# Four tiles of v projected inside the feed-forward attention, sine products on GpSimd, v's weights loaded first and kept

**Profiler page.** One profiled execution on the slowest core, in us unless ns is written; L12 is line 12 of the kernel. 1 busy time (PEld: TensorE's weight loads), 2 busy tenths in 40 slices (PEclk: granted clock), 3 DMA queues, 4 the chain that ended last, 5 costly groups with the idle time before them and its releaser, 6 DMA issues.

```text
span 1806.5 us, 51960 instructions; the slowest of 8 cores (1795.0 to 1806.5 us)
## 1 busy us (share of the span) xinstructions
PE 1560.6 (86%) x21068; PEld 1045.3 (58%) x21068; DVE 1174.4 (65%) x2613; ACT 1228.3 (68%) x1532; POOL 453.5 (25%) x600
## 2 busy tenths in 40 slices
PE   5787789998899998787849777999889999969786
PEld 1265544445777887365525555444477888846554
DVE  6456678875667777466656467788756777767122
ACT  1159865557889996159931998555598899821996
POOL 2101100003347777101120010000132677750000
PEclk9899999998999999899969999999999999989998
DMA  9614833238122221415863365323541222150122
GB/s 227 111 32 93 119 65 88 79 92 190 32 43 43 49 43 35 74 49 156 169 135 80 69 124 93 77 83 87 153 91 37 43 50 43 32 83 12 44 81 90
DMA packets 261468, 148.95 MB, mean 82 GB/s; under 512 B 229924, under 2 KB 230964, under 8 KB 261240
## 3 DMA queue, kind: packets, MB, share of 16 engines
q1 hardware_dynamic: 230502, 71.61, 20.8%
q0 software_dynamic: 29632, 73.74, 17.0%
q10 hardware_dynamic: 1106, 0.28, 0.1%
HBM read 78.67 MB, written 33.62 MB: 62 GB/s over the span
## 4 chain that ended last, share of the span: by engine, by line
PE 57%; ACT 26%; DMA 7%; DVE 4%; issue 4%; POOL 2%; POOLq 0%; DVEq 0%
PE ps L622 18%; PE ps L714 12%; ACT reg_a L838 10%; ACT scr L838 7%; PE ps L691 7%; PE ps L670 5%; PE ps L516 3%; PE ps L513 3%; ACT pt L838 3%; PE ps L529 3%; ACT scr L916 3%; DMA big_b<-qk_strm 2%; DMA y<-x_res 2%; ACT qk_strm L916 1%; DMA wselg<-ffn_wq,sel_rows 1%
## 5 line engine op out<-in xcount | busy, mean ns | idle before, releaser
L916 ACT ACTIVATE scr<-ps 128x1024 bf16<-128x1024 f32 x364 | 354.6, 1034 | 47.8 <-PE ps L691 47.2
L568 PE MATMUL ps<-qk_strm 64*128 64x128 bf16 x4096 | 195.7, 220 | 86.8 <-ACT reg_a L838 37.8
L838 ACT ACTIVATE reg_a<-ps 128x1024 bf16<-128x1024 f32 x256 | 237.3, 1130 | 4.1 <-PE ps L568 4.0
L714 PE MATMUL ps<-big_b,scr 128*128 128x129 bf16 x2912 | 225.2, 222 | 12.2 <-DVE zstrip L1239 8.2
L622 PE MATMUL ps<-big_b,reg_a 128*128 128x512 bf16 x1024 | 228.2, 381 | 3.2 <-DVE zstrip L1098 3.2
L568 PEld LDWEIGHTS ps<-qk_strm 64*128 64x128 bf16 x4096 | 124.0, 95 | 151.4 <-issue 140.8
L714 PEld LDWEIGHTS ps<-big_b,scr 128*128 128x128 bf16 x2912 | 176.3, 98 | 37.7 <-issue 19.0
L916 ACT ACTIVATE qk_strm<-ps 128x1024 bf16<-128x1024 f32 x180 | 180.1, 1037 | 17.1 <-PE ps L691 16.7
L622 PEld LDWEIGHTS ps<-big_b,reg_a 128*128 128x128 bf16 x1024 | 100.4, 98 | 125.7 <-issue 6.3
L838 ACT ACTIVATE scr<-ps 128x1024 bf16<-128x1024 f32 x172 | 168.2, 1112 | 5.3 <-PE ps L568 5.3
L1480 POOL TENSOR_TENSOR scr<-scr,tri_bf 128x256 bf16<-128x256 bf16 x172 | 116.7, 682 | 164.7 <-ACT scr L916 164.5
(11 more groups left out here) (171 smaller groups left out, 2754.9 us busy)
## 6 DMA issues: line engine op xcount, KB each, us to landing
x_res<-x POOLq DMA_DIRECT2D x32, 512.0 KB, 10.8
y<-x_res POOLq DMA_DIRECT2D x32, 512.0 KB, 3.9
vhat_d<-vprod SPq DMA_DIRECT2D x32, 258.0 KB, 3.0
zstrip<-attn_wvT POOLq DMA_DIRECT2D x16, 512.0 KB, 3.9
qhat_d<-zstrip SPq DMA_DIRECT2D x32, 256.0 KB, 2.0
big_b<-vhat_d POOLq DMA_DIRECT2D x4, 1032.0 KB, 7.7
big_b<-attn_wqT POOLq DMA_DIRECT2D x16, 256.0 KB, 5.3
big_b<-attn_wkT POOLq DMA_DIRECT2D x16, 256.0 KB, 4.9
```

What stands on the lines that cost most here:

```text
L568: i = t.matmul(pw[:, hi * 512 + j * 128:hi * 512 + (j + 1) * 128], k.ksel[hi * 64:(hi + 1) * 64, hp * S + kt * 128:hp * S + (kt + 1) * 128 ...
L714: i = t.matmul(k.pb[m % 2][:, hi * 129:(hi + 1) * 129], k.p_core[n % 6][:, c0:c0 + 128], k.values(kt)[:, p * 129:(p + 1) * 129], start=(kt ...
L838: s.activation(out=k.p_ffn[ci][n % 6], in_=ffn_buffer(k, "scores", n), func=AF.Exp, scale=0.125)._wait_ge(k.fs, FFN_GROUPS * f + n + 1).th ...
L916: s.activation(out=k.p_core[n % 6], in_=core_buffer(k, "scores", n), func=AF.Exp, scale=0.125)._wait_ge(k.cs, CORE_GROUPS * b + n + 1).the ...
```

**Old kernel.**

| what | value |
|---|---|
| median of 3 runs | 1808.83 us (1806.79 to 1977.3) |
| the profiled execution's own time | 1808.33 us |
| its span in the trace, slowest core | 1806.5 us |
| busy over the span | PE 1560.6, ACT 1228.3, DVE 1174.4, POOL 453.5 us |
| first feed-forward attention, first batch (116.4 to 248.4 us) | 132.0 us: PE 100.74, DVE 78.25, ACT 120.03, POOL 12.30 busy |
| the same, second batch (997 to 1125 us) | 128.0 us: PE 98.97, DVE 78.52, ACT 119.90, POOL 12.42 |
| projection of q, k, v, first batch (248.4 to 416 us) | 167.6 us: PE 167.34, DVE 137.00, ACT 84.68, POOL 2.41 |
| the same, second batch (1125 to 1294 us) | 169.0 us: PE 168.68, DVE 136.71, ACT 84.71, POOL 2.42 |

**Computes.**

```python
x = x + 0.5 * ffn(layernorm(x))     # ffn: 4 of 16 heads chosen by a router, dense softmax attention, Wo
x = x + attn(layernorm(x))
x = x + 0.5 * ffn(layernorm(x))

def attn(x):                        # 8 heads of 2 x 64
    q = rotary(rmsnorm(x @ Wq.T)); k = rotary(rmsnorm(x @ Wk.T)); v = x @ Wv.T
    a = softmax(causal(q @ k.T / 8))
    out = (a[:, :, 0] - lam * a[:, :, 1]) @ v
    return (layernorm(out) * (1 - LAMBDA_INIT)) @ Wproj.T
# rotary: [x1*c + x2*s, -x1*s + x2*c]
```

**Change tried.** Tiles 0 to 3 of v are projected in quarters (256 columns each) between groups of the feed-forward attention, each through a buffer of the score ring, with VectorE emptying it. v's weights load ahead of q's and k's; in the first batch VectorE sums and GpSimd centres them. The q and k strips wait for a fixed group of the exponentials. In the first batch's projection stage the bf16 weights are written to DRAM, and the second batch loads them from there. The sine products of rotary go from VectorE to GpSimd.

```diff
+V_TILES = 4
+VALUES = 4 * V_TILES
+VALUE_NS = [n for u in range(5, NT) for n in ((8 * u + 4,) if u % 2 else (8 * u + 4, 8 * u + 6))]
+QKV_UNITS = [(tt, w) for tt in range(NT) for w in range(3) if w < 2 or tt >= V_TILES]
+def ffn_ring(ci):
...
+        if ci == 0 and n in VALUE_AT:
+            ring.append(("value", VALUE_AT[n]))
...
+def pe_ffn_value(t, k, f, e):
+    b, (tt, quarter) = f // 2, divmod(e, 4)
+    ffn_released(t, k, f, FFN_AT[0]["value", e])
...
+    for fc in range(NC):
+        m = t.matmul(ffn_buffer(k, f, "value", e)[:, 0:256], k.reg_a[:, fc * S + tt * 128:fc * S + (tt + 1) * 128],
+                     k.wselg[:, fc * D + quarter * 256:fc * D + (quarter + 1) * 256], start=(fc == 0), stop=(fc == NC - 1))
+    m.then_inc(k.fi, 1)
...
 def dve_ffn_attn: norm_after
         dve_ln_stats(v, k, c, L, i)
+        evict_value(8 * (i + 2) + 4)
         if i >= 2:
             dve_ln_apply(v, k, c, L, i - 2)
+        evict_value(8 * (i + 2) + 6)
...
+    sum_at = [(0, 1, 2), (3, 4, 5), (6, 7)] if f == 0 else []
...
 def dve_attn_qkv
             v.tensor_tensor(halves(temps[2 + w]), halves(temps[w]), cosb, ALU.mult)._wait_ge(
                 k.ap_norm, n + w + 1).then_inc(*c.on(k.ap_cos))
-            v.tensor_tensor(halves(temps[4 + w]), halves(temps[w])[:, :, ::-1, :], sinb, ALU.mult).then_inc(*c.on(k.ap_sin))
...
+def pool_sines(g, k, c, b, tt):
+    n = 32 * b + 2 * tt
+    halves = lambda a: a.rearrange("p (h e d) -> p h e d", e=2, d=32)
+    if n:
+        g.wait_ge(k.ap_rope, n)
+    for w in range(2):
+        sinb = k.sinb_bf[:, tt * 32:(tt + 1) * 32][:, None, None, :].broadcast_to([128, 16, 2, 32])
+        g.tensor_tensor(halves(k.pt[:, w * 1024:(w + 1) * 1024]), halves(k.vstrips[:, w * 1024:(w + 1) * 1024])[:, :, ::-1, :],
+                        sinb, ALU.mult)._wait_ge(k.ap_norm, n + w + 1).then_inc(*c.on(k.ap_sin))
...
 def pool_ffn
-        strips = [(c, name) for c in range(NC) for name in ("attn_wqT", "attn_wkT", "attn_wvT")]
...
+        if b:
+            for ch in range(NC):
+                g.dma_start(out=k.wselg[:, ch * D:(ch + 1) * D], in_=chunk(k.wqkv_d[2], ch)).then_inc(k.d_aw[2], 16)
+        else:
+            for ch in range(NC):
+                if ch >= 4:
+                    pool_centre_values(g, k, c, ch - 4)
+                    g.wait_ge(k.wv, ch - 3)
+                g.dma_start(out=k.wv_strips[ch % 4], in_=chunk(w["attn_wvT"], ch)).then_inc(k.d_wv[ch % 4], 16)
...
+        for j in range(2 * NC):
+            i, ch = j // NC, j % NC
+            g.wait_ge(k.fe, FFN_GROUPS * f + STRIPS_FROM + STRIP_GROUPS * j)
+            src = k.wqkv_d[i] if b else w[("attn_wqT", "attn_wkT")[i]]
+            g.dma_start(out=slot[i][:, ch * D:(ch + 1) * D], in_=chunk(src, ch)).then_inc(k.d_aw[i], 16)
...
 def pool_attn
+    for tt in range(NT - 1):
+        pool_sines(g, k, c, b, tt)
+        if b == 0 and tt in (2, 5, 8):
+            pool_keep_weights(g, k, tt // 3)
     g.wait_ge(k.ap, 32 * b + 31)
...
+    pool_sines(g, k, c, b, NT - 1)
     for n in range(CORE_GROUPS):
```

More of the change, by code:

```diff
@@ L91, in __init__ @@
         self.khat_d = nc.dram_tensor("khat_d", [S, D], BF16, kind="Internal").ap()
+        self.wqkv_d = [nc.dram_tensor(f"w{n}_d", [D, D], BF16, kind="Internal").ap() for n in "qkv"]
         self.vhat_d = nc.dram_tensor("vhat_d", [S, NH * 129], BF16, kind="Internal").ap()
@@ L170, in __init__ @@
         self.v_rows = (self.vprod, self.vprod2)
+        self.v_inside = [self.zstrip[:, 1536 + 1032 * i:2568 + 1032 * i] for i in range(2)]
         self.ln_slots = (self.vprod2[:, 0:D], self.vprod[:, 0:D])
@@ L182, in __init__ @@
         self.z_tiles = [self.zstrip[:, i * 1024:(i + 1) * 1024] for i in range(4)]
-        self.wv_strip = zf[:, 1024:2048]
-        self.wv_mean = self.zst[:, 260:268]
+        self.wv_strips = [self.big_b.bitcast(F32)[:, (4 + i) * D:(5 + i) * D] for i in range(4)]
+        self.wv_means = [self.zst[:, 8 * i:8 * i + 8] for i in range(NC)]
         self.z_turned = [self.qk_strm[:, 6144 + i * 1024:7168 + i * 1024] for i in range(2)]
@@ L206, in __init__ @@
         self.d_wo = a("d_wo")
-        self.d_aw = [a(f"d_aw{i}") for i in range(2)]
-        self.d_wv = a("d_wv")
+        self.d_aw = [a(f"d_aw{n}") for n in "qkv"]
+        self.d_wv, self.d_kept = self.d_early, a("d_kept")
         self.d_qk = [a(f"d_qk{i}") for i in range(4)]
@@ L226, in __init__ @@
         self.route = {}
-        for n in ("diag", "row", "nmx", "soft", "hot", "idx", "rows", "ds", "ge", "sum", "hotg", "hotb", "cols", "gb",
+        for n in ("diag", "row", "nmx", "soft", "hot", "idx", "rows", "ds", "ge", "sum", "hotg", "cols", "gb",
                   "gbv", "crow", "crow_ev", "bias"):
@@ L232, in __init__ @@
         self.fq, self.fq_ev, self.vinit, self.fv, self.fv_ev = a("fq"), a("fq_ev"), a("vinit"), a("fv"), a("fv_ev")
+        self.fi, self.fi_ev = a("fi"), a("fi_ev")
+        self.d_vi = self.d_first[4:6]
         self.fs, self.fe, self.fa, self.ff, self.fo, self.fr = a("fs"), a("fe"), a("fa"), a("ff"), a("fo"), a("fr")
@@ L236, in __init__ @@
         self.ap_norm, self.ap_cos, self.ap_sin, self.ap_rope = a("ap_norm"), a("ap_cos"), a("ap_sin"), a("ap_rope")
-        self.wv = a("wv")
+        self.wv, self.wv_sum = a("wv"), a("wv_sum")
         self.av, self.av_ones, self.av_ev = a("av"), a("av_ones"), a("av_ev")
@@ L351 @@
 CORE_AT = {e: i for i, e in enumerate(CORE_RING)}
[L356 to L362, removed]
+V_TILES = 4
+V_LATER = NT - V_TILES
+VALUES = 4 * V_TILES
+VALUE_NS = [n for u in range(5, NT) for n in ((8 * u + 4,) if u % 2 else (8 * u + 4, 8 * u + 6))]
+VALUE_AT = {n: e for e, n in enumerate(VALUE_NS)}
+QKV_UNITS = [(tt, w) for tt in range(NT) for w in range(3) if w < 2 or tt >= V_TILES]
+QKV_AT = {unit: i for i, unit in enumerate(QKV_UNITS)}
+def ffn_ring(ci):
+    ring = [("scores", 0), ("scores", 1), ("scores", 2)]
+    for n in range(0, FFN_GROUPS, 2):
+        ring += [("scores", m) for m in (n + 3, n + 4) if m < FFN_GROUPS]
+        if n % 8 == 2 and n > 16:
+            ring.append(("out", n // 8 - 2))
+        if ci == 0 and n in VALUE_AT:
+            ring.append(("value", VALUE_AT[n]))
+    ring += [("unused", i) for i in range(-len(ring) % 3 + 1 if len(ring) % 3 != 1 else 0)]
+    return ring + [("out", NT - 2), ("out", NT - 1)]
+FFN_RING = [ffn_ring(ci) for ci in range(2)]
+FFN_AT = [{e: i for i, e in enumerate(ring)} for ring in FFN_RING]
 EARLY_FROM = 12
@@ L378, in rstd_count, with ffn_buffer @@
     return sum(len(g) for g in LN_GROUPS[:L]) + sum(lo <= tt for lo, hi in LN_GROUPS[L])
-def ffn_buffer(k, kind, n):
-    return k.psc[FFN_AT[kind, n] % 3]
+def ffn_buffer(k, f, kind, n):
+    return k.psc[FFN_AT[f % 2][kind, n] % 3]
 def z_uses(f, i):
@@ L542, in ffn_released @@
         return
-    kind, n = FFN_RING[at - 3]
-    t.wait_ge(*((k.fe, FFN_GROUPS * f + n + 1) if kind == "scores" else (k.fr, 16 * f + n + 1)))
+    kind, n = FFN_RING[f % 2][at - 3]
+    if kind == "scores":
+        t.wait_ge(k.fe, FFN_GROUPS * f + n + 1)
+    elif kind == "out":
+        t.wait_ge(k.fr, 16 * f + n + 1)
+    elif kind == "value":
+        t.wait_ge(k.fi_ev, VALUES * (f // 2) + n + 1)
+    else:
+        ffn_released(t, k, f, at - 3)
 def pe_ffn_out(t, k, f, i):
-    ffn_released(t, k, f, FFN_AT["out", i])
+    ffn_released(t, k, f, FFN_AT[f % 2]["out", i])
     t.wait_ge(k.d_zf[i % 3], 16 * z_uses(f, i))
-    ob = ffn_buffer(k, "out", i)
+    ob = ffn_buffer(k, f, "out", i)
     for half in range(2):
@@ L556, in pe_ffn_out @@
     m.then_inc(k.fo, 1)
+def pe_ffn_value(t, k, f, e):
+    b, (tt, quarter) = f // 2, divmod(e, 4)
+    ffn_released(t, k, f, FFN_AT[0]["value", e])
+    if e == 0:
+        values_weighted(t, k, b)
+    if quarter == 0:
+        t.wait_ge(*ln_landed(k, 3 * b + 1, tt))
+    for fc in range(NC):
+        m = t.matmul(ffn_buffer(k, f, "value", e)[:, 0:256], k.reg_a[:, fc * S + tt * 128:fc * S + (tt + 1) * 128],
+                     k.wselg[:, fc * D + quarter * 256:fc * D + (quarter + 1) * 256], start=(fc == 0), stop=(fc == NC - 1))
+    m.then_inc(k.fi, 1)
 def pe_ffn_attn(t, k, f):
@@ L563, in scores @@
         blocks = group_blocks(FFN_BLOCKS, n)
-        pw = ffn_buffer(k, "scores", n)
-        ffn_released(t, k, f, FFN_AT["scores", n])
+        pw = ffn_buffer(k, f, "scores", n)
+        ffn_released(t, k, f, FFN_AT[f % 2]["scores", n])
         for j, hi in itertools.product(range(GROUP), range(2)):
@@ L600, in pe_ffn_attn @@
             pe_ffn_out(t, k, f, n // 8 - 2)
+        if f % 2 == 0 and n in VALUE_AT:
+            pe_ffn_value(t, k, f, VALUE_AT[n])
     attend(FFN_GROUPS - 1)
@@ L610, in pe_ffn, with values_weighted @@
         pe_ffn_out(t, k, f, NT - 1)
+def values_weighted(t, k, b):
+    if b == 0:
+        t.wait_ge(k.wv, NC)
+    else:
+        t.wait_ge(k.d_aw[2], 16 * NC)
 def pe_attn_qkv(t, k, b):
@@ L616, in pe_attn_qkv @@
         t.wait_ge(k.d_aw[i], 128 * (b + 1))
-    t.wait_ge(k.wv, 8 * (b + 1))
```

(116 more changed lines are left out.)

**Outcome.** Change in run time: +3.7%.

The changed kernel is slower: its time over the kernel before is 1.0371, 95% interval 1.034 to 1.0402. The median of its four runs is 1906.51 us (1865.5 to 1932.64), of before's four 1829.87 us; two of the four and some of before's had one die at a lower clock, so the medians lie too high, and the ratio leaves those out. The profiled executions are 1865.5 us for the changed kernel (span 1864.0) and 1808.33 us for the kernel before (span 1806.5): 57.5 us of span.

What follows compares the result with a forecast made beforehand. The projection stage was to decide, bound by VectorE's serial chain with GpSimd's sines: two batches of 40 (projection stage) + 3 (mask products) + 2 (feed-forward attention) make 90 us more, 1898, shaded to 1888 us, range 1822 to 1925.

Steps and rivals of the forecast that it cites:

- The chain sets the pace, so the matmuls taken out buy little: Projection stage: VectorE's serial chain per tile gives 10.1 us even with full overlap, against 10.4 now, despite 14.5 us fewer matmuls.
- The two engines take turns: Projection stage: GpSimd's sines and VectorE's cosines may not overlap; earlier, a mask product took 1.14 us and a cosine 1.16.
- The cycle would be 13.0 us, the stage 40 us longer: Projection stage: with a little overlap 13.0 us a tile, times 16 is 208 us, 40 more than before.
- the 13.6 of strict turns: Projection stage: a tile's cycle in us if VectorE and GpSimd take turns, with two sines at 4.9 us.
- Shaded from 1898 to 1888, for partial overlap: Whole kernel: the summed forecast of 1898 us was lowered to 1888 because the engines might partly overlap.
- The feed-forward attention grows by 0 to 4 us: Feed-forward attention, paced by ScalarE: sixteen v projections of about 1 us roughly fit, so the stage changes by 0 to +4 us.
- The last tile's sines hold up the first mask products by about 3 us: Start of the attention after the projection stage: GpSimd's last sines delay its first mask products, about 3 us.
- A kernel not slower, if the engines overlap fully and a sine costs well under 2 us: Projection stage falls to about 155 us, kernel to about 1785; chances 0.09 faster by over 2%, 0.16 within 2%.

**Why the prediction was right, and where a term was too large.**

The main cause: the sine products, moved to GpSimd, lengthened a serial chain. In VectorE's queue a tile's work ran sums, root, norms, cosines, adds, and the next tile's sums stood behind the adds, which wait for the sines. This cycle became 11.81 us a tile, and TensorE, which had set the pace at 10.4 us a tile, waited. The projection stage, measured to the last transpose of k, grew by 27 us in each batch, 54 of the 57.5 us between the two profiled executions; 23 to 24 of each 27 lie in the cycles between the second tile and the last. With the sines back on VectorE and all else of the change kept, the loss was gone (0.9953 of before). The forecast was 79 us more, 1888; the ratio measured was 1.0371, where the forecast makes 1.044.

- *The chain sets the pace, so the matmuls taken out buy little.* Right. Moving the sines alone, with all of v's matmuls left in the stage, gave a stage of 205 us, and the whole change 203 and 205. With the sines back on VectorE and the rest of the change kept, the kernel took 1799.87 us, 0.9953 of before (0.9921 to 0.9985): the other parts are a small gain.
- *The two engines take turns.* Right. The untouched cosines went from 0.68 to 2.49 us on average, each ending just behind a sine. A sine takes 2.12 us with VectorE idle and 2.8 us beside its norms and cosines. The price here is about 0.7 us a sine and 1.8 us a cosine. The Trainium skill (GPSIMD Engine Reference, section 1, Specifications) says that GpSimd's ports to SBUF are shared with VectorE, with contention when VectorE has two SBUF inputs or uses a two-port mode; the trace agrees.
- *The cycle would be 13.0 us, the stage 40 us longer.* This is the term that was mis-sized: 11.81 us and 27 us. A sine was priced from the mask product's length at 2.4 us, and takes 2.12, which makes 0.6 us a pair. The four adds were counted at 0.42 us each, but start 0.33 us apart, 1.3 us together and not 1.7. The rest, 0.2 us against 13.0 and 0.8 against the 13.6 of strict turns, is no overlap of the two engines either: in one tile of the trace the norms end at 335.81 us, then sine, cosine, sine and cosine at 337.79, 338.35, 340.33 and 340.87. A turn adds 2.0 us for a sine and 0.55 for a cosine, less than the 2.12 and 0.69 that each takes by itself.
- *Shaded from 1898 to 1888, for partial overlap.* The shading went the right way by luck: the turns were strict, and it was the sizes above that were too large.
- *The feed-forward attention grows by 0 to 4 us.* It grew by 0.4 and 2.5 us. Sixteen projections of about 1 us fit into TensorE's idle time beside the exponentials.
- *The last tile's sines hold up the first mask products by about 3 us.* Right in kind, and larger: in both batches the first mask product starts 7.1 us after the attention proper's first exponential, as the sines end, where it was 2.0 before. This delay lies inside the stage as measured here, so it is part of the 27 us; behind it the attention proper grew by 3.1 and 0.2 us, for reasons not traced.
- *A kernel not slower, if the engines overlap fully and a sine costs well under 2 us.* A sine costs 2.12 us, and the order of VectorE's queue mattered more than that. With the next tile's two sums put ahead of the cosines, and nothing else altered, the sums and the root ran beside the sines, the cycle fell to 9.0 us, and the kernel took 1799.97 us, 0.9949 of before (0.9932 to 0.9966). The sines are not too slow for GpSimd; they were too slow for the place in the chain. Nor does the move gain anything clear by itself: with the sines on VectorE the cycle was 9.15 us where VectorE set the pace, and the kernel with the sines put back took 0.9953 of before.

What stays open: how much of the half per cent gained comes from the projection of v, and how much from the loads and kept copies, was not separated.

**What to carry to other kernels.**

Before work goes to a slower, idle engine, write down what its old engine does while it waits: if the queue has only work that needs the result, the whole length of the moved instruction joins the cycle. Put the next tile's independent work in between, and choose for it instructions that the trace shows running at full length beside the other engine, as the sums do here. And when a stage gets shorter on its busiest engine, price the next chain: here the rest of the change, four tiles of v taken out above all, shortened the stage by 8 us a batch with the sines on VectorE, and by 1.6 us and nothing with the sines on GpSimd.

**What the hardware showed.**

An instruction with a single SBUF tensor input can take turns with GpSimd too. In the changed kernel two normalizations of 128x1024 (f32 in, bf16 out), 0.80 us each a few microseconds earlier, ran into a pair of sines and took 5.14 us together (start, us):

```profile
244.74 0.80 DVE L1046 TENSOR_SCALAR vprod<-x_res,stats 128x1024 bf16<-128x1024 f32 x1
...
259.68 5.56 POOL L1495 TENSOR_TENSOR pt<-vstrips,sinb_bf 128x1024 bf16<-128x1024 bf16 x2 [27.64 <-DVE vstrips L1260]
260.65 5.14 DVE L1046 TENSOR_SCALAR vprod<-x_res,stats 128x1024 bf16<-128x1024 f32 x2
```

The sums (128x1024 f32 in, one input, 1.2 us) did not: with the next tile's sums put ahead of the cosines, they ran beside a sine and took 1.2 us as well. An instruction that waits for its turn is counted as busy, so VectorE looked busier by 41 us in a stage in which it did less.
